# One counter for the exponentials, a plain last-but-one unit, results by ScalarE and a new order in a four-layer graph kernel

## The diff under test

One semaphore counts all groups of exponentials in place of four; consumers of the scores' banks wait for the last inverse alone. Unit 14 takes its output, convolution and pooling products in plain form. ScalarE computes the results of units 13, 14 and the first graph of 15 in two passes, in place of one VectorE pass. The order of nearly every engine's list is new; in six steps (those of a "B" unit behind an "A" unit) the values of the unit before come right behind the scores, and all its transposes ahead of them. The core of the diff, with the loop's order shown for TensorE only:

```diff
 SEEDED = range(2, 4)
 IN_PSUM = (0, 1)
 STORE_LAG = 6
-PLAIN = 15
+PLAIN = 14
+BY_ACT = ((13, 0), (14, 0), (15, 0))
 LAST_LAG = 6
...
-        exp_done = [sem(f"exp_done{g}") for g in range(GROUPS)]
+        exp_done = sem("exp_done")
...
+        def result_done(p, part=0):
+
+            u = unit_of["B", p]
+            at = BY_ACT.index((u, part)) if (u, part) in BY_ACT else None
+            if at is not None:
+                return result_by_act, at + 1
+            ahead = [x for x in BY_ACT if x < (u, part)]
+            return normed["D"], p + 1 + part - len(ahead)
...
             def keep_warm(products):
 
-                pe.wait_ge(exp_done[0], NB * (last_unit + 1))
-                for b in IN_PSUM:
-                    pe.wait_ge(inv_ready[b], last_unit + 1)
+                pe.wait_ge(inv_ready[NB - 1], last_unit + 1)
...
                 if u == 0:
                     pe.wait_ge(masks_ready, 1)
                 else:
-                    for b in IN_PSUM:
-                        pe.wait_ge(inv_ready[b], u)
+                    pe.wait_ge(inv_ready[NB - 1], u)
                 for g in range(GROUPS):
                     if u > 0 and g in SEEDED:
                         continue
-                    if u > 0:
-                        pe.wait_ge(exp_done[g], NB * u)
                     mm(scores[g][:], ident_bf[:], mask[units[u][0]][:].rearrange("p a b -> p (a b)"),
...
             def step(u):
-                if is_unit(u - 2, "A"): output(u - 2)
-                if is_unit(u, "A"): project(u, 1, "k")
+                if is_unit(u, "B"): project_v(u)
+                if is_unit(u, "B"): score_mask(u)
+                if is_unit(u - 5, "B"): pool_product(u - 5)
+                if is_unit(u + 1, "B"): transpose_input(u + 1)
                 if is_unit(u - 1, "B"): probs_transpose(u - 1, 1)
-                if is_unit(u, "B"): project(u, 0, "q")
-                if is_unit(u, "B"): project(u, 1, "k")
-                if is_unit(u - 2, "B"): output(u - 2)
-                if is_unit(u + 1, "B"): transpose_input(u + 1)
-                if is_unit(u - 5, "B"): pool_product(u - 5)
-                if is_unit(u, "B"): project_v(u)
+                if is_unit(u - 1, "A"): probs_transpose(u - 1, 0)
+                if is_unit(u - 1, "A"): probs_transpose(u - 1, 2)
                 if is_unit(u - 1, "A"): probs_transpose(u - 1, 1)
+                if is_unit(u - 1, "A"): probs_transpose(u - 1, 3)
+                if is_unit(u, "B"): score(u, 0)
                 if is_unit(u, "A"): score_mask(u)
-                if is_unit(u - 1, "A"): probs_transpose(u - 1, 0)
-                if is_unit(u, "B"): score_mask(u)
-                if is_unit(u, "B"): score(u, 0)
                 if is_unit(u, "B"): score(u, 1)
                 if is_unit(u - 1, "B"): probs_transpose(u - 1, 0)
+                if is_unit(u, "A"): score(u, 0)
                 if is_unit(u, "B"): score(u, 2)
                 if is_unit(u, "B"): score(u, 3)
-                if is_unit(u - 1, "A"): probs_transpose(u - 1, 2)
-                if is_unit(u, "A"): score(u, 0)
                 if is_unit(u, "A"): score(u, 1)
                 if is_unit(u, "A"): score(u, 2)
-                if is_unit(u - 1, "A"): probs_transpose(u - 1, 3)
                 if is_unit(u, "A"): score(u, 3)
+                if is_unit(u - 1, "A"): values(u - 1)
+                if is_unit(u - 1, "B"): probs_transpose(u - 1, 2)
+                if is_unit(u - 2, "B"): mix(u - 2)
                 if is_unit(u - 1, "B"): probs_transpose(u - 1, 3)
-                if is_unit(u - 1, "A"): values(u - 1)
-                if is_unit(u - 2, "B"): mix(u - 2)
-                if is_unit(u - 1, "B"): probs_transpose(u - 1, 2)
+                if is_unit(u, "A"): project_v(u)
                 if is_unit(u - 3, "B"): convolve(u - 3)
-                if is_unit(u, "A"): project_v(u)
+                if is_unit(u + 1, "A"): project(u + 1, 0, "q")
                 if is_unit(u - 1, "B"): values(u - 1)
-                if is_unit(u + 1, "A"): project(u + 1, 0, "q")
+                if is_unit(u - 1, "A"): output(u - 1)
+                if is_unit(u + 1, "B"): project(u + 1, 0, "q")
+                if is_unit(u + 1, "B"): project(u + 1, 1, "k")
+                if is_unit(u - 1, "B"): output(u - 1)
+                if is_unit(u + 1, "A"): project(u + 1, 1, "k")
 
             for u in steps:
                 step(u)
 
-            project(last_unit - 1, 0, "q")
-            output(last_unit - 3)
-            project(last_unit - 1, 1, "k")
...
-                        sp.wait_ge(normed["D"], p + 1 + part)
+                        sp.wait_ge(*result_done(p, part))
...
-                last.then_inc(exp_done[g], 1)
+                last.then_inc(exp_done, 1)
...
-                act.wait_ge(exp_done[g], NB * u)
-                for b in IN_PSUM:
-                    act.wait_ge(inv_ready[b], u)
+                act.wait_ge(inv_ready[NB - 1], u)
...
+            def result_by_scalar(u, part=0):
+
+                p, turn = units[u][1], BY_ACT.index((u, part)) + 1
+                act.wait_ge(centre_ready, p + 1 + part)
+                act.wait_ge(rstd_ready["D"], p + 1 + part)
+                if p >= 2 and part == 0:
+                    act.wait_ge(result_stored[p % 2], 16 * (p // 2))
+                for b in graphs(u, part):
+                    last = nc.scalar.activation(result[p % 2][:, b, :], x_in("D", p)[:, b, :], ACT.Identity,
+                                                bias=centre_D[p % 2][:, b:b + 1])
+                last.then_inc(centred_D_ready, 1)
+                act.wait_ge(centred_D_ready, turn)
+                for b in graphs(u, part):
+                    last = nc.scalar.activation(result[p % 2][:, b, :], result[p % 2][:, b, :], ACT.Identity,
+                                                scale=rstd("D", p)[:, b:b + 1])
+                last.then_inc(result_by_act, 1)
...
-                for g in range(GROUPS):
-                    dve.wait_ge(exp_done[g], NB * u + b + 1)
+                dve.wait_ge(exp_done, (NB * u + b + 1) * GROUPS)
...
+                if (u, part) in BY_ACT:
+                    of = span(u, part)
+                    stt(out=minus_sum[:, of], in0=mean_var("D", p)[:, of, 0], scalar=-1.0, in1=pool_relu[:, of],
+                        op0=ALU.mult, op1=ALU.subtract).then_inc(minus_sum_ready, 1)
+                    dve.wait_ge(minus_sum_ready, BY_ACT.index((u, part)) + 1)
+                    tt(centre_D[p % 2][:, of], minus_sum[:, of], pool_relu[:, of], ALU.add).then_inc(centre_ready, 1)
+                    return
...
             def normalise_d(u, part=0):
+
+                if (u, part) in BY_ACT:
+                    return
```

More of the change, by code:

```diff
@@ L210, in gnn_kernel @@
         centre_ready = sem("centre_ready")
+        minus_sum_ready = sem("minus_sum_ready")
+        centred_D_ready = sem("centred_D_ready")
+        result_by_act = sem("result_by_act")
         def mean_var(s, p):
@@ L612, in _ @@
             probs_transpose(1, 3)
-            project_v(2)
             probs_transpose(1, 2)
             transpose_input(3)
+            project_v(2)
             values(1)
+            project(3, 0, "q")
+            output(1)
             transpose_graph()
+            project(3, 1, "k")
             def step(u):
-                if is_unit(u - 2, "A"): output(u - 2)
-                if is_unit(u, "A"): project(u, 1, "k")
+                if is_unit(u, "B"): project_v(u)
+                if is_unit(u, "B"): score_mask(u)
+                if is_unit(u - 5, "B"): pool_product(u - 5)
+                if is_unit(u + 1, "B"): transpose_input(u + 1)
@@ L666, in _ @@
             score(last_unit - 1, 3)
+            probs_transpose(last_unit - 2, 2)
             probs_transpose(last_unit - 2, 3)
+            values(last_unit - 2)
+            transpose_input(last_unit)
             project_v(last_unit - 1)
-            probs_transpose(last_unit - 2, 2)
-            transpose_input(last_unit)
-            values(last_unit - 2)
+            output(last_unit - 2)
             pool_product(9)
+            project(last_unit, 1, "k")
             project(last_unit, 0, "q")
-            output(last_unit - 2)
-            project(last_unit, 1, "k")
             score_mask(last_unit)
             probs_transpose(last_unit - 1, 0)
+            probs_transpose(last_unit - 1, 1)
             probs_transpose(last_unit - 1, 2)
-            probs_transpose(last_unit - 1, 1)
             score(last_unit, 0)
@@ L697, in _ @@
             probs_transpose(last_unit, 2)
-            keep_warm(1)
             convolve(last_unit - 1)
             values(last_unit, 1)
+            pool_product(last_unit - 2)
+            output(last_unit, 1)
+            mix(last_unit)
+            convolve(last_unit)
             keep_warm(1)
-            output(last_unit, 1)
-            pool_product(last_unit - 2)
+            mix(last_unit, 1)
+            pool_product(last_unit - 1)
```

(116 more changed lines are left out.)

225 lines of the change are left out of this document (100 added, 125 removed).

## The computation

```python
# x: 128 graphs x 128 nodes x 256 features, adj: 128 x 128, 8 heads of 32
x = layernorm(x + L0(x))   # o = masked attention(x) @ w_proj + b_proj; o + ln(o)*gamma + beta
x = layernorm(x + L1(x))   # masked attention with biases on q, k, v; @ Wo + bo
x = layernorm(x + L2(x))   # norm_adj @ (x @ weight) + bias
x = layernorm(x + L3(x))   # C = adj @ x + b;  relu of (adj @ x + C - adj @ x), max over features
```

## The kernel as it stood

| what | value |
|---|---|
| median of 3 runs | 225.35 us |
| profiled execution, its own time | 226.39 us |
| its span (slowest core, 7) | 224.6 us |
| the other cores' spans | 222.3 to 223.3 us |
| busy: TensorE / its weight loads | 213.3 (95%) / 184.3 (82%) us |
| busy: ScalarE, VectorE, GpSimd | 193.5 (86%), 182.1 (81%), 146.7 (65%) us |
| VectorE residue of the heads (line 1108), mean | 685 ns |
| GpSimd residue of the pooling input (line 1471), mean | 1280 ns |

### One profiled run, no edit

One profiled execution on the slowest core, in us unless ns is written; L12 is line 12 of the kernel. 1 busy time (PEld: TensorE's weight loads), 2 busy tenths in 40 slices (PEclk: granted clock), 3 DMA queues, 4 the chain that ended last, 5 costly groups with the idle time before them and its releaser, 6 DMA issues.

```text
span 224.6 us, 6580 instructions; the slowest of 8 cores (222.3 to 224.6 us)
## 1 busy us (share of the span) xinstructions
PE 213.3 (95%) x2327; PEld 184.3 (82%) x2327; DVE 182.1 (81%) x501; ACT 193.5 (86%) x739; POOL 146.7 (65%) x162
## 2 busy tenths in 40 slices
PE   7979999899999999999999999999999999999981
PEld 2768798788798989988997899898998979788740
DVE  1440797798988768887999798998899999899995
ACT  4568999999999999999899999999998989995311
POOL 3155467686846693779578775889474937768761
PEclk9996999999999999999999999999999999999997
DMA  6994020023000300022000100010000100001112
GB/s 148 289 291 151 1 96 1 3 50 96 3 0 3 93 3 3 3 47 50 0 3 4 48 3 0 3 48 3 0 4 0 50 1 3 0 4 48 49 48 93
DMA packets 5072, 9.80 MB, mean 44 GB/s; under 512 B 560, under 2 KB 944, under 8 KB 5040
## 3 DMA queue, kind: packets, MB, share of 16 engines
q1 hardware_dynamic: 5040, 9.38, 14.0%
HBM read 7.28 MB, written 2.10 MB: 42 GB/s over the span
## 4 chain that ended last, share of the span: by engine, by line
PE 38%; ACT 19%; POOL 18%; DVE 13%; issue 9%; DVEq 0%; POOLq 0%; ACTq 0%
ACT probs L822 11%; PE ring L400 9%; POOL probs L1465 8%; PE ring L456 6%; PE ring L416 5%; PE ring L481 5%; PE scores L446 4%; PE ring L469 3%; ACT pT L838 3%; PE scores L334 2%; POOL resid_C L1434 2%; POOL pool_lo L1471 2%; PE scores L432 2%; POOL resid_B L1434 2%; DVE stats_C L1136 1%
## 5 line engine op out<-in xcount | busy, mean ns | idle before, releaser
L1465 POOL TENSOR_TENSOR probs<-probs,inv_denom 128x512 f32<-128x512 f32 x64 | 67.2, 1064 | 39.6 <-DVE inv_denom L1102 39.6
L822 ACT ACTIVATE probs<-scores,neg_max 128x128 f32<-128x128 f32 x256 | 87.6, 472 | 3.2 <-DVE neg_max L1096 2.2
L822 ACT ACTIVATION_READ_ACCUMULATOR probs<-scores,neg_max 128x1 f32 x256 | 67.2, 282 | 0.0
L1096 DVE TENSOR_REDUCE neg_max<-scores 128x4 f32<-128x512 f32 x64 | 40.2, 682 | 3.5 <-PE scores L446 3.3
L838 ACT COPY pT<-ring 128x512 f32<-128x512 f32 x64 | 37.8, 651 | 5.0 <-PE ring L456 5.0
L456 PE MATMUL ring<-ident,probs 128*128 128x128 f32 x256 | 36.5, 278 | 1.9 <-POOL probs L1465 1.9
L456 PEld LDWEIGHTS ring<-ident,probs 128*128 128x128 f32 x256 | 28.8, 141 | 6.3 <-issue 2.8
L446 PEld LDWEIGHTS scores<-kT,qT 32*128 32x128 f32 x512 | 17.2, 186 | 4.5 <-issue 4.0
L446 PE MATMUL scores<-kT,qT 32*128 32x128 f32 x512 | 20.3, 283 | 0.0
L469 PE MATMUL ring<-pT,v 128*32 128x128 f32 x512 | 18.7, 277 | 0.0
L1102 DVE RECIPROCAL inv_denom<-scores 128x8 f32<-128x8 f32 x32 | 6.6, 206 | 14.8 <-ACT probs L822 14.3
(11 more groups left out here) (159 smaller groups left out, 593.4 us busy)
## 6 DMA issues: line engine op xcount, KB each, us to landing
x_turned<-in_x_turned SPq DMA_DIRECT2D x8, 256.0 KB, 3.5
x_in_A<-in_x SPq DMA_DIRECT2D x8, 256.0 KB, 3.3
out<-result SPq DMA_DIRECT2D x7, 256.0 KB, 2.0
stage_A<-in_w_A SPq DMA_DIRECT2D x4, 256.0 KB, 5.1
stage_B<-in_w_B SPq DMA_DIRECT2D x2, 512.0 KB, 8.3
later_rows<-in_later_rows SPq DMA_DIRECT2D x1, 388.0 KB, 10.0
first_rows<-in_first_rows SPq DMA_DIRECT2D x1, 256.0 KB, 6.4
stage_conv<-in_w_conv SPq DMA_DIRECT2D x1, 256.0 KB, 11.0
```

The source lines that it names most:

```text
L822: last = nc.scalar.activation(probs[s][:, b, h, :], scores[g][:, slot * P:(slot + 1) * P], ACT.Exp, bias=neg_max[s][:, g, slot:slot + 1], ...
L1096: nc.vector.tensor_reduce(neg_max[u % 2][:, g, :], scores[g][:].rearrange("p (n k) -> p n k", k=P), AX_X, ALU.max, negate=True).then_inc(m ...
L1465: tt(probs_, probs_, by, ALU.mult).then_inc(probs_ready[b * FC + c], 1)
```

## Forecast, written ahead of the run

TensorE was taken to bound the middle, a chain of waits mostly over VectorE the last 15 us. 225.35 - 0.8 (bursts) - 0.5 (unit 14's TensorE work) - 2.0 (tail) - 0.5 (start) = 221.5 us, range 217.8 to 225.5.

## On the chip

Run time stayed within half a per cent, down by 0.48%.

| what | before | after |
|---|---|---|
| median | 225.45 us (8 runs) | 224.46 us (8 runs, 224.22 to 224.66) |
| ratio to before, 95% interval | | 0.9952 [0.9934, 0.9969] |
| slowest core's span in the profile | 224.6 us | 222.9 us |

What follows compares the result with a forecast made beforehand.

Steps and rivals of the forecast that it cites:

- The middle: From 120 to 140 us: only less or cheaper TensorE work shortens the time; ScalarE caps the gain at about 4%.
- Six bursts of values put right behind the scores: Middle: each burst saves a pair of tile changes, 6 x 0.2 = 1.2 us, of which 0.8 counted.
- The strongest way to the other side: Transposes ahead of scores make TensorE wait for GpSimd's scaling: 1 us in each of six steps, 228 us; slower 0.10.
- The counter: Middle: the counters and dropped waits cost nothing that the profile rows show, so no gain was counted.
- Unit 14 plain: Unit 14's output and convolution: 2 x 0.5 us off TensorE, 0.5 of 1.0 counted; residues also go.
- The tail: Last 15 us, waits mostly over VectorE: 3.2 us off VectorE, 1.3 off GpSimd's step, 2.0 counted.
- the residues' share: Unit 14, counted in the tail: two residues of 0.69 us off VectorE, one of 1.28 off GpSimd.
- The start: First stages: fewer gaps by the new order, 0.5 us.

## Afterwards

### Why the prediction was wrong

**The outcome.** The kernel took 224.46 us, 0.9952 [0.9934, 0.9969] of before; 221.5 was forecast, range 217.8 to 225.5. The time lay in the range, whose upper end was the time before, and the direction held, but 1.1 us came for 3.85. What the change earned is the move of three results from VectorE to ScalarE in the tail: with them put back on VectorE the kernel took 225.77 us, ratio 1.0005 [0.9989, 1.0021], and from unit 15's scores to the end 32.97 us in place of 31.52. The other parts cancel: the start gains 0.86 us, while the stretch from unit 1 to unit 15, in its new order, loses 1.96 (0.76 + 0.40 + 0.80). An estimated 0.2 to 0.4 us of the 1.1 are the clock: in 15 of 47 executions of the kernel before, one or two cores show a lower mean clock and a span over 1 us longer than the others', and in none of the kernel after does one. On such a core that was traced, the clock was at 1.2 in place of 2.4 GHz for 3.4 us near the start, which cost 1.25 us. The forecast had no term for this.

**The middle, forecast as bound by TensorE since it was busy 20.00 of 20 us: the step that failed.** The forecast took a full record for a full engine, and so counted any TensorE time saved as kernel time. But two neighbouring steps of the loop, that of a B unit and that of the A unit behind it, form a cycle of two legs. From the scores of a B unit the time runs over ScalarE's exponentials, whose last one frees the banks for the next A unit; from the scores of A it runs over TensorE's list to the next B. Shown by the same copy of 0.5 us added to ScalarE in either: in the first leg it made the pair 24.68 for 24.18 us and the kernel 226.27 us, in the second it left the pair at 24.18 and the kernel at 224.85. Taking a wait of 0.30 us from TensorE in the first leg changed nothing (224.44), nor did filling ScalarE's idle 0.53 us in the second (224.61). Taking 1.4 us off TensorE in the second leg shortened that leg, by 0.65 us, until it met GpSimd's scaling; put into the first, the 1.4 us lengthened that one by 1.06. The kernel before already had such waits inside its full record: in that window TensorE's next mask came 0.38 us behind a product behind which the next comes after 0.24 when nothing is waited for, with no idle time recorded. The Trainium skill, in "Perfetto Trace Analysis", section "Identifying the Most-Contended Engine", says that the busy share of matmul is not a good measure of how close TensorE is to its roofline, since its instructions are pipelined. The trace agrees that the record is not the cost: in the values' burst four products start together every 0.09 us, and each is recorded with 0.27.

**Six bursts of values put right behind the scores, forecast at 0.2 us each, 0.8 counted: nothing came.** The saving exists, though smaller. Eight transposes between scores and values took 1.02 us, the same eight ahead of the scores add 0.87 (16 in a row take 1.84 us to the scores, each more 0.109), so one change of tile saved is 0.15 us. Rows tile to columns tile is a change as well, where the forecast had it nearly free. The Trainium skill, in "TensorEngine Tiling (Array Packing)", section "Key Properties", states that changing the tiling mode drains TensorE; the trace agrees, with gaps of about 0.2 us between the last product of the scores and the first of the values. But the saving lies in the leg that ScalarE sets, so it could not shorten the pair: 24.16 us before, 24.17 after. The eight transposes went with it into TensorE's leg, which grew from 13.27 to 14.2 us. ScalarE's leg shrank from 10.87 to 9.98, as two copies of late transposes no longer stood ahead of its first exponential, which came 1.96 us behind the scores for 2.76.

**The strongest way to the other side, transposes ahead of the scores, 1 us in each of six steps and 228 us.** (Six more than 221.5 are 227.5.) The size was right and the mechanism was not. The six legs grew by 0.72 to 1.72 us, 6.4 in all. But TensorE did not wait there for GpSimd's scaling, as that way had it: the leg grew by the 0.87 us of the transposes themselves. And the rival left out that the same move shortens the other leg, which gave back 4.0 in all. What was not given back came at the ends of the loop, above all in the leg into unit 13, where five uses of a ring of four banks made TensorE wait 0.53 us for VectorE; that leg grew by 1.72 and the next shrank by 0.25.

**The counter, forecast at nothing.** With one counter in place of four alone, the kernel measured 0.9954 [0.9928, 0.9981], 1.0 us. Its trace shows 0.57 of it, in the steps up to unit 4, the last steps and the tail, none in the middle; against the executions of the kernel before in which no clock fell it is 0.6. The forecast was too low here by about that much.

**Unit 14 plain, forecast at 0.5 us of TensorE and 2.7 of residues, partly counted.** Alone it measured 0.9979 [0.9965, 0.9992], 0.5 us, of which 0.36 are the clock falls of the kernel before in that comparison and the rest is open; its tail did not shorten (32.99 us for 32.95). The products are somewhat shorter than forecast: plain ones start 0.216 us apart, so four take 0.86, where twelve of the split take 1.42. The residues are not on the path: with one of 0.69 us gone VectorE's next normalisation, counted from unit 15's scores, started 0.41 earlier and ended 0.03 earlier.

**The tail, 2.0 us counted.** It came to 1.43, and the results' move alone explains it (1.45), of 1.78 us taken off VectorE (0.73 and 1.05). The direction and the mechanism held for the results; the residues' share was too much, as they gave nothing.

**The start, forecast at 0.5 by fewer gaps.** From unit 0 to unit 1 it gained 0.86 us and from 1 to 4 lost 0.76, 0.10 in all. The gaps are not fewer: TensorE stood idle 1.54 to 1.93 us a core between the scores of units 0 and 1 before, and 1.62 to 1.72 after. It is work that left the first stretch.

### What to carry to other kernels

Where two engines are both over 95% busy, find the resource that they hand back and forth (here one set of score banks) and measure its legs: a saving counts only on the engine that sets the leg in which it lies. The cheapest probe is a harmless operation of known length, put once in each leg and watched in the trace. Take a list's order on one engine as part of the others' orders: with two transposes of each unit put back behind the scores in TensorE's list alone, and ScalarE's list left as it was, the kernel took 227.46 us, 3 more. And before a difference of 1 us is put down to an edit, look at each core's clock in every execution: one core that loses 1.3 us sets the time of all eight.

### What the runs showed of the hardware

A change between scores tiled to 32 rows and values tiled to 32 columns costs about as much as one between tiled and full products: a gap of 0.20 us to the next product, for 0.09 within a burst. A tiled burst of 32 products of the values took 1.01 us with no wait inside. TensorE's record can hide a wait: of one of 0.27 us, 0.09 are recorded as idle, and of one of 0.12 nothing, as each product is recorded with some 0.27 us. The granted clock fell to 1.2 GHz for 3.4 us on one core behind an idle stretch of 1.93 us, which cost 1.25 us there; in another kernel it fell on three cores of eight near a wait of 2.05 us ahead of the same product, while a core with a wait of 2.06 kept its clock. Plain products of 32-bit floats, 128x128 by 256 columns, start 0.216 us apart, and those of the split into two parts 0.118.
